# Another order of work at the start and at the end of a convolution and quantised FFN kernel

### What does this kernel compute?

```python
# x, ctx: (8, 256, 512); ssm_kernel: (64, 512); head_dim 8; w1: (2048, 512); w2: (512, 2048)
def _layernorm(x, axis=-1, eps=1e-05):
    m = jnp.mean(x, axis=axis, keepdims=True)
    v = jnp.var(x, axis=axis, keepdims=True)
    return (x - m) / jnp.sqrt(v + eps)
...
        kv = jnp.einsum('bhil,bhjl->bijhl', k_, v_)
        kv_f = jnp.fft.rfft(kv, n=fft_size)
        kernel_f = jnp.fft.rfft(ssm_kernel, n=fft_size)
        y = jnp.fft.irfft(kv_f * kernel_f, n=fft_size)[..., :L]
        out = y + kv * D[None, None, None, :, None]
        out = jnp.einsum('bijhl,bhil->bjhl', out, q_)
...
        def simple_rms_norm(x, dim):
            rms = jnp.sqrt(jnp.mean(x * x, axis=-1, keepdims=True) + EPS_RMS)
            return x / rms * dim ** (-0.5)
        def activation_quant(x):
            scale = 127.0 / jnp.clip(jnp.max(jnp.abs(x), axis=-1, keepdims=True), EPS_Q)
            return jnp.clip(jnp.round(x * scale), -128, 127) / scale
        def weight_quant(w):
            return jnp.sign(w) * jnp.mean(jnp.abs(w))
        def bit_linear(x, w, b, dim_in):
            x_norm = simple_rms_norm(x, dim_in)
            x_q = activation_quant(x_norm)
            w_q = weight_quant(w)
            return jnp.einsum('bsd,od->bso', x_q, w_q) + b
        h = bit_linear(x, w1, b1, DIM)
        h = jax.nn.gelu(h, approximate=False)
        return bit_linear(h, w2, b2, INNER)
    x = x + _L0_xattn_ref(ctx_2048, ctx_2048, _layernorm(x, axis=-1), L0_xattn_ssm_kernel, L0_xattn_D, 8)
    x = x + _L0_ffn_ref(_layernorm(x, axis=-1), L0_ffn_w1, L0_ffn_b1, L0_ffn_w2, L0_ffn_b2)
```

### What was edited?

At the start, the row statistics of tiles 2 and 3 are taken an iteration earlier, and the clearing of z and the sum of weight block 0 move ahead of the first iteration. Blocks 1 and 2 are summed by ScalarE and blocks 13 to 15 by VectorE in iteration 2. The second weight load follows the first band load. At the end, tile 12's second product moves into the drain, around the transposes of tile 15's attention. VectorE folds head 0 of tile 15 (GpSimd did) and rounds the tokens of tiles 14 and 15. Tile 15's first product adds its bias last. Tile 13's rounded g is turned on TensorE, no longer by DMA, and tiles 13, 14 and 15 have separate buffers for g and its transpose. The core of the diff:

```diff
@@ -143,8 +143,8 @@
         w_sign = [gq[:, 0:2 * L], gq[:, 2 * L:4 * L], x1[1][:].bitcast(BF16), x1_b2[1][:].bitcast(BF16)]
         SIGNS = len(w_sign)
         abs_dump = sb("abs_dump", [P, 2 * L], BF16)
-        summed_by_vector = [0, 1, 2]
-        summed_by_scalar = [3, 4, 5, 6, 7, 8, 9, 10, 11, 12, 13, 14, 15]
+        summed_by_vector = [0, 13, 14, 15]
+        summed_by_scalar = [1, 2, 3, 4, 5, 6, 7, 8, 9, 10, 11, 12]
         w_dump = sb("w_dump", [P, 2 * L], BF16)
         square_dump = w_dump[:].rearrange("p (a n) -> p a n", a=2)
         b1_cols = sb("b1_cols", [P, INNER // P])
...
@@ -160,9 +160,10 @@
         W_BANKS = len(w_bank)
 
 
-        g_last = z[:, 0:INNER]
-        gq_t_last = prod[0][:].rearrange("p a b c -> p (a b c)")[:, 0:INNER // 2].bitcast(BF16).rearrange(
-            "p (a b) -> p a b", b=P)
+        prod_flat = [prod[i][:].rearrange("p a b c -> p (a b c)") for i in range(2)]
+        gq_t_last = [gq_t] + [prod_flat[0][:, i * INNER // 2:(i + 1) * INNER // 2].bitcast(BF16).rearrange(
...
@@ -444,10 +448,6 @@
             def drain(j):
 
                 store(j - 1, 0)
-                wait_for_gq(j - 1, 1, 0, True)
-                turn_g(0)
-                wait_for_gq(j - 1, 1, 1, True)
-                turn_g(1)
                 store(j - 1, 1)
                 store(j, 0, last=True)
                 store(j, 1, last=True)
...
@@ -461,9 +461,10 @@
             sp.dma_start(b1_cols[:], b1.rearrange("(p n) -> p n", p=P)).then_inc(b1_in, 16)
             sp.wait_ge(kern_step, 2)
             sp.dma_start(kern_dram[:], kern_rev[:]).then_inc(kern_stored, 16)
-            load_weights(range(0, 2))
+            load_weights(range(0, 1))
             sp.wait_ge(kern_stored, 16)
             load_band(0, 0, False)
+            load_weights(range(1, 2))
             load_x_and_c(0, 1, False)
...
@@ -663,15 +677,17 @@
             def iteration(j, p, prepare, attend, first, second):
                 now, one, two_, three, nxt = (before(j, p, n)[:2] for n in (0, 1, 2, 3, -1))
                 start = 2 * j + p if isinstance(j, int) else 99
-                if prepare and start:
+                if prepare and start > 2:
                     turn_c(*nxt)
                 convolve_head(*now, 0, range(2, 4))
                 if start == 0:
+                    turn_q(*now, False)
+                    turn_weights(range(0, 1))
+                if start in (1, 2):
                     turn_c(*nxt)
-                    turn_weights(range(0, 1))
                 if start == 2:
                     total_weights(0)
-                if attend:
+                if attend and start > 2:
                     turn_attention(*one)
                 if start == 1:
                     turn_weights(range(6, 7))
...
@@ -704,57 +724,57 @@
                 if start == 3:
                     total_weights(1)
                     pe.wait_ge(w2_turned, 16 * (2 * W_PAIRS - TURNED))
-                if not prepare:
-                    turn_attention(*now)
-                if second:
+                if prepare and second:
                     second_product(*three, range(0, KB))
...
             def drain(j):
 
                 turn_tokens(j, 0, True)
+                second_product(j - 1, 0, range(0, KB // 2))
+                turn_attention(j, 1)
+                second_product(j - 1, 0, range(KB // 2, KB))
                 turn_factors(j, 0)
-                first_product_last(j, 0, xq_t)
+                first_product_last(j, 0, xq_t, range(0, 2))
                 turn_tokens(j, 1, True, cent_last_ints)
+                first_product_last(j, 0, xq_t, range(2, NCH))
                 turn_factors(j, 1)
-                first_product_last(j, 1, xq_t_last)
-                second_product(j - 1, 1, range(0, KB))
-                turn_g_last(j, 0)
-                second_product_last(j, 0)
-                turn_g_last(j, 1)
-                second_product_last(j, 1)
+                first_product_last(j, 1, xq_t_last, range(NCH))
+                for i in range(3):
+                    turn_g_last(i)
+                    second_product_last(i)
 
             pipeline(pe, iteration, drain)
...
@@ -900,31 +921,32 @@
             nc.scalar.activation(gelu_first[:], rounder[:], ACT.Gelu).then_inc(table_loaded, 1)
             place_c(0, 0)
             square_c(0, 0, False)
+            sign_weights(range(0, 1))
             make_q(0, 0)
-            sign_weights(range(0, 1))
-            place_q(0, 0, False)
 
             def iteration(j, p, prepare, attend, first, second):
                 now, one, two_, three, nxt = (before(j, p, n)[:2] for n in (0, 1, 2, 3, -1))
                 start = 2 * j + p if isinstance(j, int) else 99
                 if start == 0:
-                    sign_weights(range(1, 3))
+                    sign_weights(range(1, 2))
+                    sum_weights(range(1, 2))
+                    place_q(*now, False)
+                    sign_weights(range(2, 3))
+                    sum_weights(range(2, 3))
+                if start == 1:
...
             def drain(j):
 
                 place_factors(j, 0, True)
-                round_g(j - 1, 1, 0)
-                quantise_g(j - 1, 1, 0, True)
-                round_tokens(j, 1, cent_last)
-                round_g(j - 1, 1, 1)
-                quantise_g(j - 1, 1, 1, True)
+                act.wait_ge(folded_ready, 2 * TILES)
+                gelu(j, 0, False, 0, g_last[1])
+                gelu(j, 0, False, 1, g_last[1])
+                square(j, 0, 0, g_last[1])
                 place_factors(j, 1, False, xq_t_last)
-
-                act.wait_ge(folded_ready, 2 * TILES - 1)
-                act.wait_ge(last_fold_step, 2)
-                for p, to in ((0, g_last), (1, g)):
-                    gelu(j, p, False, 0, to)
-                    for n in range(1, NCH):
-                        gelu(j, p, False, n, to)
-                        square(j, p, n - 1, to)
-                    square(j, p, NCH - 1, to)
-                    if p == 0:
-                        round_g(j, 0, 0, g_last, rounded=last_rounded[0])
-                round_g(j, 1, 0, g, rounded=last_rounded[0])
-                place_last_half(j, 1)
+                gelu(j, 0, False, 2, g_last[1])
+                square(j, 0, 1, g_last[1])
+                gelu(j, 0, False, 3, g_last[1])
+                square(j, 0, 2, g_last[1])
+                square(j, 0, 3, g_last[1])
+                round_g(j - 1, 1, 0, g_last[0], rounded=last_rounded[0])
+                act.wait_ge(conv_ready, 2 * LB * TILES)
+                gelu(j, 1, False, 0, g_last[2])
+                for n in range(1, NCH):
+                    gelu(j, 1, False, n, g_last[2])
+                    square(j, 1, n - 1, g_last[2])
+                square(j, 1, NCH - 1, g_last[2])
+                for i in (1, 2):
+                    round_g(j, i - 1, 0, g_last[i], rounded=last_rounded[0])
+                    place_last_half(i)
 
             pipeline(act, iteration, drain)
...
@@ -1010,32 +1032,17 @@
                     pool.wait_ge(conv_ready, 2 * LB * (t - 1))
                 pe_.tensor_tensor(*products_of(p, half), ALU.mult).then_inc(prod_ready[half], 1)
 
-            def fold_last(j, p):
-
-                t = 2 * j + p
-                pool.wait_ge(z_ready, LB * t + 2)
-                pool.wait_ge(attn_ready, 2 * t - 1)
-                for into, one, other in fold_rows(0):
-                    pe_.tensor_tensor(into, one, other, ALU.add).then_inc(last_fold_step, 1)
-                for step, (into, other) in enumerate(fold_folded(0)):
-                    pool.wait_ge(last_fold_step, 1 + step)
-                    pe_.tensor_tensor(into, into, other, ALU.add).then_inc(last_fold_step, 1)
-
...
@@ -1341,8 +1358,10 @@
 
             dve.wait_ge(c_t_ready, 2)
             v.tensor_tensor(*products_of(0, 0), ALU.mult).then_inc(prod_ready[0], 1)
+            clear_slots(0)
+            clear_slots(1)
             make_shift1(0, 0)
-            clear_slots(0)
+            sum_weights(0)
 
...
@@ -1399,83 +1411,100 @@
                 start = 2 * j + p if isinstance(j, int) else 99
                 if second:
                     largest_g(*three, range(3, NCH))
-                if prepare:
+                if prepare and start not in (1, 2):
                     stats1(*nxt)
                 if second:
                     combine_largest(*three, prepare)
-                elif prepare:
-                    dve.wait_ge(stats1_ready, start + 2)
-                if prepare:
+                elif start == 0:
+                    dve.wait_ge(stats1_ready, 2)
+                if prepare and start not in (1, 2):
                     mean1(*nxt)
                     variance1(*nxt)
-                if start == 0:
-                    clear_slots(1)
-                    dve.wait_ge(z_cleared, 2)
-                    sum_weights(0)
-                    sum_weights(1)
                 if second:
```

(146 more changed lines are left out.)

161 lines of the change are left out of this document (83 added, 78 removed).

### Where does the old version spend its time?

How to read it: one execution, slowest core, us unless ns; L and a number is a source line. 1 busy time by engine, 2 the same in 40 slices (tenths; PEclk the granted TensorE clock), 3 DMA queues, 4 the chain that set the end, 5 groups by cost and what they waited for, 6 DMA issues and landing times.

```text
span 359.0 us, 6243 instructions
## 1 busy us (share of the span) xinstructions
PE 318.9 (89%) x1571; PEld 205.2 (57%) x1588; DVE 286.4 (80%) x723; ACT 249.9 (70%) x438; POOL 238.4 (66%) x332
## 2 busy tenths in 40 slices
PE   1886969886999999999999999999999999767794
PEld 0664756562757576666667575757575757333242
DVE  3698879878597979797979889897979796972552
ACT  3684849997768686868686868687787775606741
POOL 4355779794768697887878787878787772922020
PEclk9999999999999999999999999999999999988899
DMA  6998983428361819182726262635445223003012
GB/s 209 314 338 298 297 206 89 119 58 190 92 161 39 197 30 200 33 167 66 147 85 132 82 139 88 134 99 124 110 92 142 61 58 78 13 1 70 18 31 58
DMA packets 56065, 43.67 MB, mean 122 GB/s; under 512 B 40460, under 2 KB 40496, under 8 KB 56048
## 3 DMA queue, kind: packets, MB, share of 16 engines
q1 hardware_dynamic: 56048, 43.47, 48.4%
HBM read 29.73 MB, written 4.29 MB: 95 GB/s over the span
## 4 chain that ended last, share of the span: by engine, by line
PE 71%; DVE 15%; issue 4%; ACT 4%; DMA 2%; POOL 2%; SPq 1%; ACTq 0%; DVEq 0%; POOLq 0%
PE ps_y L536 35%; PE ps_f L632 13%; PE ps_y L580 8%; PE ps_f L580 6%; PE ps_t L550 2%; DVE gmaxs L1274 2%; DMA x_in<-in_x 2%; DVE z L1179 2%; PE ps_f L741 1%; PE ps_t L516 1%; DVE z L1173 1%; DVE w1s L1370 1%; PE ps_t L505 1%; DVE folded_head L1190 1%; PE ps_f L588 1%
## 5 line engine op out<-in xcount | busy, mean ns | idle before, releaser
L536 PE MATMUL ps_y<-prod,band 128*128 128x288 f32 x640 | 169.6, 415 | 3.5 <-ACT g L836 1.6
L536 PEld LDWEIGHTS ps_y<-prod,band 128*128 128x128 f32 x640 | 118.4, 193 | 33.8 <-issue 1.8
L1011 POOL TENSOR_TENSOR prod<-c_ext 128x1024 f32<-128x1024 f32 x31 | 72.8, 2369 | 4.4 <-ACT c_ext L776 4.4
L1033 POOL TENSOR_TENSOR folded_head<-folded_head 128x352 f32<-128x352 f32 (+1 forms) x60 | 48.6, 831 | 34.6 <-DVE folded_head L1191 34.6
L1173 DVE TENSOR_TENSOR z<-ps_y,q_ext 128x384 f32<-128x384 f32 x64 | 35.4, 553 | 22.6 <-PE ps_y L536 21.1
L632 PE MATMUL ps_f<-w2s,gq_t 128*128 128x512 bf16 x223 | 51.8, 386 | 0.1
L1179 DVE TENSOR_TENSOR z<-ps_y,q_ext 128x512 f32<-128x512 f32 x64 | 43.6, 681 | 0.0
L861 ACT ACTIVATE g<-g,rounder,to_int 128x1024 f32<-128x1024 f32 x29 | 35.8, 1236 | 10.3 <-DVE to_int L1241 10.3
L1274 DVE TENSOR_REDUCE gmaxs<-g 128x1 f32<-128x512 f32 x60 | 37.2, 674 | 1.4 <-ACT g L836 1.3
L632 PEld LDWEIGHTS ps_f<-w2s,gq_t 128*128 128x128 bf16 x224 | 22.3, 100 | 27.0 <-issue 1.6
L845 ACT ACTIVATE w_dump<-g 128x512 bf16<-128x512 f32 x60 | 37.4, 628 | 0.0
(11 more groups left out here) (159 smaller groups left out, 501.6 us busy)
## 6 DMA issues: line engine op xcount, KB each, us to landing
band<-kern_reversed SPq DMA_DIRECT2D x32, 256.0 KB, 3.8
w_stage<-in_L_ffn_w SPq DMA_DIRECT2D x10, 512.0 KB, 7.5
c_in<-in_ctx SPq DMA_DIRECT2D x16, 256.0 KB, 3.7
x_in<-in_x SPq DMA_DIRECT2D x16, 256.0 KB, 3.7
x_res<-in_x SPq DMA_DIRECT2D x16, 256.0 KB, 4.1
out<-y_out SPq DMA_DIRECT2D x16, 256.0 KB, 2.9
y_out<-in_L_ffn_w SPq DMA_DIRECT2D x2, 512.0 KB, 4.5
gq_t<-in_L_ffn_w SPq DMA_DIRECT2D x2, 512.0 KB, 5.2
```

What stands on the lines that cost most here:

```text
L536: last = nc.tensor.matmul(ps_y[lb][:, SKIP:NPR], band[p][:, head, at:at + P], prod[p][:, mb, head, SKIP:], start=(mb == 0), stop=(mb == lb))
L1011: pe_.tensor_tensor(*products_of(p, half), ALU.mult).then_inc(prod_ready[half], 1)
L1033: pe_.tensor_tensor(into, into, other, ALU.add).then_inc(sum_step, 1)
```

### How fast was the old version?

| | before |
|---|---|
| median of 3 runs | 365.37 us (364.2 to 365.83) |
| profiled execution: time / span | 360.75 us / 359.0 us |
| busy share of the span: PE, DVE, ACT, POOL | 89%, 80%, 70%, 66% |
| chain that ended last: PE, DVE, issue, ACT | 71%, 15%, 4%, 4% |
| granted TensorE clock, mean | 0.981 |

### What was predicted before the run?

TensorE was taken to set the pace between the two ends, so only the start and drain counted: 365.37 - 2.5 (start) - 4 (drain) = 358.9 us, range 354.5 to 363.5 us.

### Did it help?

Run time went down by 3.6%.

The changed kernel takes 349.63 us (median of 4 runs, 349.07 to 350.74) against 364.78 us before (360.38 to 365.83). The ratio is 0.9637, with a 95% interval of 0.9578 to 0.9697.

The account below looks back on a forecast made before the run.

Parts of the forecast that it names:

- The drain was forecast to give 4 us: After the last convolution: three TensorE waits of 7.46 us saved, less added work and delay for tiles 13 and 15; 4 us net.
- the sum of three waits: Drain: TensorE's stops before tile 15's attention transposes (3.36 us), tile 14's factors (3.06) and for gelu (1.04) counted as saved.
- The wait of 3.06 us for tile 14: Drain: TensorE's stop before tile 14's factors goes, as its tokens are scaled and placed before tile 15's attention is finished.
- The 1.04 us for gelu: Drain: TensorE's longest of several stops while gelu frees banks for tile 15, counted as saved.
- 1.24 us of transposes: Drain: a cost for tile 13's 16 transposes on TensorE, at 0.62 us for eight.
- about 1 us of placing for tile 13: Drain: a cost of about 1 us, a wait for the placing of tile 13's halves.
- The third charge: Drain: VectorE's extra fold and rounding delay tile 15's attention by an estimated 1 us.
- The start was forecast to give 2.5 us: Start: about 2.5 us gained, less than VectorE's 3.05 us, since ScalarE takes two sums while making signs and loads land no sooner.
- 3.05 us of sums: Start: three weight sums (0.72, 1.21, 1.12 us) leave VectorE's chain, one into a wait for x, two to ScalarE.
- The base: Whole kernel: the time before the change, 365.37 us, from which the forecast gains were subtracted.

### Why was the prediction wrong?

The direction was right and the mechanism in the drain was right as far as it went, but the size was off in both terms.

**The drain was forecast to give 4 us; it gave 12.4.** With the drain's part of the change alone the kernel took 348.2 us (ratio to before 0.9576, 0.9516 to 0.9637), with the start's part alone 362.34 us (0.9992, 0.9934 to 1.0049). From the last convolution to the end the traces show 51.4 us before, 39.0 us after, 38.9 us with the drain's part alone and 51.4 us with the start's part alone. The main cause is the order of instructions on VectorE and ScalarE in the drain: tile 14 no longer stands behind tile 15's statistics nor behind tile 13's rounding, so TensorE goes through both tiles' first products almost without a stop. Moving one VectorE instruction back, the placing of tile 14's tokens, made the changed kernel 5.6 us slower (355.18 us). Moving one ScalarE instruction back, the rounding of tile 13, made it 5.4 us slower (355.06 us). The two were not undone together; that they add up is argued, not shown. Nor was the move of tile 12's second product, or the separate buffers, tried without the rest.

**The step that failed is the sum of three waits, 3.36 + 3.06 + 1.04 = 7.46 us, as what the drain would save.** From the end of the last convolution to the end of tile 15's first product the traces show 33.3 us before and 17.6 us after, 15.7 us less. Three things were missing from the sum.
- The wait of 3.06 us for tile 14 is only what tile 12's second product, 4.87 us, left uncovered. Tile 14 was late by both together. Once that product lay beside the attention's wait, the whole 9.69 us between the attention's transposes and tile 14's first product shrank to 3.01 us.
- The 1.04 us for gelu is one of several stops. Ahead of them ScalarE rounded and requantised tile 13, and rounded tile 15's tokens (325.06 to 330.32 us), and then stood 1.19 us for tile 15's factors, all ahead of tile 14's gelu, which began at 331.69 us, though tile 14's first product had begun at 324.57. That order was not looked at.
- The matmuls themselves became faster. TensorE stopped again and again, the granted clock was 0.83 from 310 to 340 us, and two first products of 16 matmuls took 5.08 (15 of them recorded) and 5.03 us; after, at 1.00, they took 3.79 and 3.62. That is 2.7 us; how much of it shortened the drain is not shown. Filling the two long waits of the old drain with idle matmuls did not bring it back: a wait of 1.27 us remained ahead of tile 14's factors, the clock was 0.84 from 330 to 340 us, and both products took 5.31 us. In the two kernels that undid one instruction, 2.35 and 1.68 us of the loss was slower matmuls behind the returned wait.

The rows of before for the second point, from ScalarE's timeline, and for the first and third, from PE's:

```profile
325.06 1.24 ACT L861 ACTIVATE g<-g,rounder,to_int 128x1024 f32<-128x1024 f32 x1 [0.58 <-DVE to_int L1241]
...
329.26 1.06 ACT L873 ACTIVATE gq<-g 128x1024 bf16<-128x1024 int16 x1
331.51 0.28 ACT L826 ACTIVATE xq_t_last<-ps_b 128x128 bf16<-128x128 bf16 x1 [1.19 <-PE ps_b L560]
331.69 1.26 ACT L836 ACTIVATE z<-ps_y,unit 128x512 f32<-128x512 f32 x2
```

```profile
315.79 4.87 PE L632 MATMUL ps_f<-w2s,gq_t 128*128 128x512 bf16 x16
...
325.13 0.61 PE L580 MATMUL ps_y<-w1s,xq_t 128*128 128x512 bf16 x1
325.96 4.47 PE L580 MATMUL ps_y<-w1s,xq_t 128*128 128x512 bf16 x14 [0.22 <-issue]
...
335.91 5.03 PE L580 MATMUL ps_y<-w1s,xq_t_last 128*128 128x512 bf16 x16
```

**The costs were near in sum, and not one by one.** The forecast charged 1.24 us of transposes and about 1 us of placing for tile 13; the stretch behind tile 15's first product grew by 3.4 us, 13.90 to 17.26, 1.1 us more than that. The third charge, 1 us of delay for tile 15's attention, did not come: it was ready 0.7 us sooner after the last convolution. VectorE's fold and sums of tile 15's second head took 5.5 us before (309.34 to 314.83), with GpSimd folding the other head at the same time, and 3.1 us after (312.75 to 315.89).

**The start was forecast to give 2.5 us, by taking 3.05 us of sums off VectorE, and gave none that the timing shows.** The three sums did leave VectorE's chain, and tile 2's convolution began 2.2 us earlier (44.13 against 46.32 us). By tile 4 the start was 1.8 us later than before (92.94 against 91.16 us). The gain was given back at named places: 2.6 us of TensorE's time waiting for GpSimd's factors, 1.3 us for the copy of q and 3.2 us for the copy of c. ScalarE stood 6.5 us in front of the sign of block 13, which had to wait for VectorE's new sum of that block, with the copy of q behind it:

```profile
65.68 1.06 ACT L918 ACTIVATE w_stage<-w_stage 128x1024 bf16<-128x1024 f32 x1 [6.50 <-DVE abs_sums L1346]
```

The waits for q and c vary between executions: in two kernels that differ from the changed one only in the drain they were 2.9 and 0.8 us, and tile 4's convolution began at 92.00 and 92.30 us. Putting two signs back into a later iteration removed the wait for c, but the kernel's 349.27 us is no clear change. The forecast took work off the engine that led the chain and did not ask which one would lead next.

**The base was another execution than the rows.** The sum took terms from a trace whose execution took 360.75 us off a median of 365.37 us. The 23 later executions of before group by granted clock: 6 at 0.979 to 0.986 took 359.97 to 361.52 us, 17 at 0.962 to 0.976 from 363.58 to 365.87 us. The changed kernel's stood at 0.988 to 0.990. Between the two profiled executions the gain is 10.6 us; the further 4.5 us of the medians (15.15 - 10.62) go with the lower clock of before's usual execution. One trace shows where that clock can cost as much. The kernel with the idle matmuls is the kernel before up to its drain, and its profiled execution stood at 0.976. Tile 4's convolution began at 94.78 us in it, 3.6 us later than in before's trace, while its drain was as long (51.5 us). Most of the loss is one second product; its row there, and then before's:

```profile
88.00 6.50 PE L632 MATMUL ps_f<-w2s,gq_t 128*128 128x512 bf16 x16
```

```profile
87.28 3.61 PE L632 MATMUL ps_f<-w2s,gq_t 128*128 128x512 bf16 x16
```

The new start begins tile 4's convolution at 91.61 to 92.94 us in the four traces that have it unaltered, later than the 91.0 and 91.2 us of the old start's two traces at a higher clock and earlier than this 94.78 us. Which of them the timed executions of before went through is not recorded, so how much of the 15.15 us the start's clock made stays open.

### What carries over to other kernels?

Read a wait in a drain as a late tile, not as a duration: what it costs is the work that was put in front of the late instruction plus the wait, and that work may fit elsewhere. Check the program order of every engine that feeds the drain, since one instruction in the wrong place (tile 14's placing behind tile 15's statistics on VectorE, tile 13's rounding ahead of tile 14's gelu on ScalarE) cost 5.6 and 5.4 us here, though those engines were busy for only 17 to 18 of 30 us in the old drain. At the start, look for the engine that leads next before pricing what is taken off the one that leads now.

### What was not expected of the hardware?

A fold on VectorE took three times as long when it met GpSimd's product. The timelines of VectorE and GpSimd after, in iteration 0:

```profile
23.60 2.96 DVE L1201 TENSOR_TENSOR folded_head<-z 128x704 f32<-128x704 f32 x1
```

```profile
21.13 4.69 POOL L1033 TENSOR_TENSOR prod<-c_ext 128x1024 f32<-128x1024 f32 x2 [3.87 <-ACT c_ext L796]
```

GpSimd's products end at 25.82 us and the fold at 26.56 us, 0.74 us later. Before, the same fold took 0.89 us, with GpSimd idle:

```profile
26.07 0.89 DVE L1190 TENSOR_TENSOR folded_head<-z 128x704 f32<-128x704 f32 x1
```

Two later folds took 1.63 and 2.64 us beside products and also ended 0.74 us behind them, so the new order at the start pays some 4.6 us on VectorE for three folds that now fall on GpSimd's products ((2.96 + 1.63 + 2.64) - 3 x 0.88). The Trainium skill, SBUF — State Buffer, section "Who interferes with whom", says that a VectorE instruction with two inputs in SBUF contends with a GpSimd instruction that reads SBUF; the trace agrees, with the fold ending 0.74 us after the product. No run was made to take this overlap away, so its share in the start's lost gain is argued.

The other surprise is how much a wait costs behind itself: after 3.25 us of waiting the next 8 matmuls took 3.59 instead of 1.90 us, close to the ratio of TensorE's two clock levels, 1.2 and 2.4 GHz. But it is not the same in every execution: behind the same wait of 2.79 us at the end of the start, the 16 matmuls of a second product took 3.61 us in the trace of before and 6.50 us in that of the kernel with the idle matmuls.
